# Attention and ternary feed-forward on 8 cores: opening's layer-norm factors and x loads, query order, output-tile eviction and last head's loads rearranged

**Profiler page.** How to read it: one execution, slowest core, us unless ns; L and a number is a source line. 1 busy time by engine, 2 the same in 40 slices (tenths; PEclk the granted TensorE clock), 3 DMA queues, 4 the chain that set the end, 5 groups by cost and what they waited for, 6 DMA issues and landing times.

```text
span 2332.5 us, 31342 instructions; the slowest of 8 cores (2311.5 to 2332.5 us)
## 1 busy us (share of the span) xinstructions
PE 2224.2 (95%) x10432; PEld 1026.2 (44%) x10432; DVE 1690.9 (72%) x2342; ACT 1049.6 (45%) x1205; POOL 94.3 (4%) x182
## 2 busy tenths in 40 slices
PE   4899799999999699999999999999999999999999
PEld 2443344444444244444444444444444444444444
DVE  5546576565665635688888888888888838999982
ACT  4688655454554420344444444444444325555540
POOL 0000000000000000000000000000000000000000
PEclk9999899999999799999999999999999999999999
DMA  7864464744756878344444444444434355555531
GB/s 218 196 106 116 86 98 83 115 79 75 127 100 96 122 177 213 78 71 72 71 71 71 72 71 71 72 72 73 72 71 73 73 144 111 114 110 110 116 82 46
DMA packets 192636, 232.95 MB, mean 100 GB/s; under 512 B 158688, under 2 KB 158944, under 8 KB 181088
## 3 DMA queue, kind: packets, MB, share of 16 engines
q0 software_dynamic: 25632, 136.33, 33.7%
q1 hardware_dynamic: 164256, 76.80, 14.6%
q10 hardware_dynamic: 2592, 17.83, 2.4%
HBM read 300.12 MB, written 23.07 MB: 139 GB/s over the span
## 4 chain that ended last, share of the span: by engine, by line
PE 86%; DMA 4%; issue 3%; ACT 3%; DVE 3%; SPq 0%; ACTq 0%; DVEq 0%
PE PS L1196 38%; PE PS L1228 19%; PE PS L1054 9%; PE PS L1155 7%; PE PS L1120 5%; PE PS L1111 2%; DMA xf<-x_kv 2%; PE PS L1086 2%; ACT QO L519 2%; DMA PTA<-P 1%; PE PS L1131 1%; PE PS L1207 1%; PE PS L1047 1%; ACT Apq L482 1%; DVE Mn L854 1%
## 5 line engine op out<-in xcount | busy, mean ns | idle before, releaser
L1196 PE MATMUL PS<-XT,W 128*128 128x512 bf16 x4096 | 914.9, 379 | 0.0
L1196 PEld LDWEIGHTS PS<-XT,W 128*128 128x128 bf16 x4096 | 400.8, 98 | 477.6
L1228 PE MATMUL PS<-Hb,WP 128*128 128x512 bf16 x2048 | 446.5, 382 | 0.0
L1228 PEld LDWEIGHTS PS<-Hb,WP 128*128 128x128 bf16 x2048 | 201.3, 98 | 244.9 <-issue 13.7
L482 ACT ACTIVATE A<-W 128x2048 bf16<-128x2048 bf16 x128 | 242.9, 1901 | 51.3 <-DVE W L706 36.4
L560 ACT ACTIVATE P<-PS,Mn 128x1024 bf16<-128x1024 f32 (+1 forms) x192 | 172.8, 900 | 199.1 <-DVE Mn L854 182.9
L597 ACT ACTIVATE ss<-PS 128x512 bf16<-128x512 f32 x128 | 76.4, 597 | 408.3 <-PE PS L1196 383.3
L1054 PE MATMUL PS<-XT,Wk 128*128 128x512 bf16 x1024 | 237.5, 387 | 15.8 <-ACT QO L519 15.8
L854 DVE TENSOR_REDUCE Mn<-PS 128x1 f32<-128x1024 f32 (+1 forms) x192 | 183.9, 958 | 77.2 <-PE PS L1086 63.4
L691 DVE TENSOR_TENSOR A<-A,sc 128x2048 bf16<-128x2048 bf16 x180 | 219.8, 1223 | 13.7 <-DVE sc L786 11.0
L698 DVE TENSOR_TENSOR A<-A,sc 128x2048 bf16<-128x2048 bf16 x180 | 219.6, 1221 | 0.4
(11 more groups left out here) (95 smaller groups left out, 1848.6 us busy)
## 6 DMA issues: line engine op xcount, KB each, us to landing
W<-wgu POOLq DMA_DIRECT2D x64, 1024.0 KB, 8.1
WP<-wp POOLq DMA_DIRECT2D x52, 512.0 KB, 5.6
xf<-x_kv ACTq DMA_DIRECT2D x16, 1024.0 KB, 6.8
Wv_sb<-Wv POOLq DMA_DIRECT2D x16, 512.0 KB, 13.7
Wk<-Wk POOLq DMA_DIRECT2D x16, 512.0 KB, 6.2
accd<-ast SPq DMA_DIRECT2D x16, 512.0 KB, 4.2
acc<-accd SPq DMA_DIRECT2D x16, 512.0 KB, 6.7
out<-ost SPq DMA_DIRECT2D x15, 512.0 KB, 3.1
```

Of the source, the lines that this page charges most:

```text
L1196: ii = e.matmul(bank(gb(hf) + gu), w[:, k * 256 + gu * 128:k * 256 + gu * 128 + 128], XT4[:, 0, k, hf * 512:hf * 512 + 512], start=(k == 0 ...
L1228: return e.matmul(bank(pb(db) + hf), WP[db % 3][:, c * 128:(c + 1) * 128], Hb[:, c * TQ + hf * 512:c * TQ + hf * 512 + 512], start=(c == 0 ...
```

**Starting point.**

- median of 3 runs: 2327.84 us (2326.39 to 2342.9)
- profiled execution: 2334.02 us, span of its slowest core 2332.5 us
- span of the eight cores: 2311.5 to 2332.5 us
- granted clock of the eight cores, mean: 0.978 to 0.987
- TensorE busy: 2224.2 us (95%)
- VectorE busy: 1690.9 us (72%)
- ScalarE busy: 1049.6 us (45%)
- first product with Wv, by the timeline: starts at 31.02 us
- moved by DMA between 40 and 80 us: 213 GB/s
- a tile in the opening on TensorE, by the timeline and chain: 0.9 us to turn, 3.45 us with Wv

**Reference program.**

```python
def _layernorm(x, axis=-1, eps=1e-5):
    m = jnp.mean(x, axis=axis, keepdims=True)
    v = jnp.var(x, axis=axis, keepdims=True)
    return (x - m) / jnp.sqrt(v + eps)

# x: (4, 2048, 2048) f32; Wq, Wk, Wv, Wo: (2048, 2048); 16 heads of 128
def attn(x, Wq, bq, Wk, bk, Wv, bv, Wo, bo):
    q = (x @ Wq + bq).reshape(b, h, t, dh)      # a reshape, no transpose: features and tokens mix
    k = (x @ Wk + bk).reshape(b, t, h, dh).transpose(0, 2, 3, 1)
    v = (x @ Wv + bv).reshape(b, t, h, dh).transpose(0, 2, 1, 3)
    logits = jnp.einsum('bhtd,bhds->bhts', q, k) * scale
    weights = softmax(logits + causal_mask, axis=-1)
    out = jnp.einsum('bhts,bhsd->bhtd', weights, v)
    out = out.transpose(0, 2, 1, 3).reshape(b, t, h * dh)
    return out @ Wo + bo

def ffn(x, w_gate_up, w_proj):                  # (16384, 2048), (2048, 8192)
    # ternary_quant: groups of 64, q = clip(round(w / mean|w|), -1, 1), times mean|w|
    gu = jnp.einsum('bsd,hd->bsh', x, ternary_quant(w_gate_up))
    gate, up = jnp.split(gu, 2, axis=-1)
    hn = rms_norm(silu(gate) * up)
    return jnp.einsum('bsh,dh->bsd', hn, ternary_quant(w_proj))

xn = _layernorm(x)
out = x + attn(xn, ...) + ffn(xn, w_gate_up, w_proj)
```

**Patch.** In the opening both ScalarE and VectorE handle a tile's factors in the same step as its statistics, so that tile 0 is scaled without the next tile; the load of tile n+3 is issued behind tile n-1's scaling, one step earlier than before; the first Wq loads wait for the eleventh scaled tile in place of the eighth. The view `Qv` writes the queries of a block of 128 in the order feature group (16), token instead of token, feature group, so that the eight elements of a run lie side by side; the mask follows that order. The output tiles, which now come in that order, are evicted by ScalarE with the bias and a view that puts the columns back, and VectorE adds the residual in place. ScalarE's absolute values of the first two gate/up pairs follow output tiles 4 and 8. In the last head the residual loads, Wo tiles 8 and 9 and the first pair's load are issued later.

```diff
--- before.py
+++ after.py
@@ -81,6 +81,7 @@
 PQ_AFTER = {5 + 7 * t + max(0, x - 1): [(t, x)] if x else [(t, 0), (t, 1)]
             for t in range(3) for x in (7, 6, 5, 4, 3, 2, 0)}
 
+O_ABS = {4: 0, 8: 1}
 O_REDUCE = {5: 0, 10: 1}
 O_QUANT = {7: 0, 12: 1}
 
...
@@ -326,7 +327,7 @@
                     e.dma_start(out=dst, in_=Pr[gp % 6][:, 0:n],
                                 transpose=True).then_inc(pt[gp % 6], 16)
             for db in range(16):
-                e.wait_ge(S["o_ev"], db + 1)
+                e.wait_ge(S["o_add"], db + 1)
                 e.dma_start(out=accd[db, :, :], in_=ast[db % 2][:, :]
                             ).then_inc(ac_st[db % 2], 16)
                 if db + 2 < 16:
@@ -382,7 +383,7 @@
                             ).then_inc(w_ld[(j + 1) % 4], 16)
 
             load_wv(0)
-            e.wait_ge(S["ln_xn"], 8)
+            e.wait_ge(S["ln_xn"], 11)
             load_wq(0)
             load_wq(1)
             e.wait_ge(S["ln_xn"], 13)
@@ -417,14 +418,13 @@
             for db in range(4, 8):
                 e.wait_ge(S["s_mm"], 12 * 13 + 4 * (db - 3))
                 load_wo(db)
-            e.wait_ge(S["f_mm"], LAST_KV + 1)
-            for db in range(8, 10):
-                e.wait_ge(S["s_mm"], 12 * 15 + 4 * (db - 8))
-                load_wo(db)
-            e.wait_ge(S["s_mm"], 12 * 15 + 8)
-            load_pair(0)
+            e.wait_ge(S["f_mm"], B_NO[14] + 1)
+            load_wo(8)
+            e.wait_ge(S["f_mm"], A_NO[15] + 1)
+            load_wo(9)
             for s in range(6):
                 e.wait_ge(pt[s], 16 * 32)
+            load_pair(0)
             load_wo(10)
             load_wo(11)
             load_pair(1)
@@ -485,33 +485,37 @@
             for n in range(4):
                 load_x(n)
             e.wait_ge(S["eps_set"], 2)
+            e.activation(lnc[0][:, 3:4], eps_ln[:, 0:1], AF.Sqrt)
             for n in range(18):
+                if n == 1:
+                    evict_turned(0)
                 if n < 16:
                     e.wait_ge(S["ln_st"], n + 1)
                     e.activation(lnc[n % 2][:, 0:1], mv[n % 2][:, 1:2],
                                  AF.Sqrt, bias=eps_ln[:, 0:1]
                                  ).then_inc(S["ln_sd"], 1)
-                if 2 <= n < 14:
-                    e.wait_ge(S["ln_xn"], n - 1)
-                    load_x(n + 2)
-                if 1 <= n < 17:
-                    m = n - 1
-                    e.wait_ge(S["ln_nm"], m + 1)
-                    if m >= 2:
-                        e.wait_ge(S["turn"], 2 * m - 2)
-                    e.activation(XN[m % 2][:, :], xf[m % 4][:, :], AF.Identity,
-                                 bias=lnc[m % 2][:, 2:3],
-                                 scale=lnc[m % 2][:, 1:2]
+                if 1 <= n < 13:
+                    e.wait_ge(S["ln_xn"], n)
+                    load_x(n + 3)
+                if n >= 5:
+                    evict_turned(n - 2)
+                if n < 16:
+                    e.wait_ge(S["ln_nm"], n + 1)
+                    if n >= 2:
+                        e.wait_ge(S["turn"], 2 * n - 2)
+                    e.activation(XN[n % 2][:, :], xf[n % 4][:, :], AF.Identity,
+                                 bias=lnc[n % 2][:, 2:3],
+                                 scale=lnc[n % 2][:, 1:2]
                                  ).then_inc(S["ln_xn"], 1)
-                if n >= 2:
-                    evict_turned(n - 2)
+                if n in (2, 3):
+                    evict_turned(n - 1)
                 if n >= 4:
                     evict_v0(n - 4)
             evict_v0(14)
             evict_v0(15)
             e.wait_ge(S["bq_set"], 1)
             e.wait_ge(S["cst"], 16 * 7)
-            Qv = QO[:, :].rearrange("p (b u k c) -> p u b k c", b=128, u=2,
+            Qv = QO[:, :].rearrange("p (b c u k) -> p u b k c", b=128, u=2,
                                     k=8)
             for n in range(32):
                 c8, tg = n // 4, n % 4
@@ -545,14 +549,13 @@
                 ).then_inc(S["f_ev"], 1)
 
             for h in range(NH):
-                if h == 15:
-                    e.wait_ge(S["f_mm"], LAST_KV + 1)
-                    for db in range(2):
-                        e.dma_start(out=xr[db][:, :], in_=xres[db, :, :]
-                                    ).then_inc(xr_ld[db], 16)
                 for p in range(12):
                     gp = 12 * h + p
                     i, first, n = PIECES[p]
+                    if gp == 15 * 12 + 8:
+                        for db in range(2):
+                            e.dma_start(out=xr[db][:, :], in_=xres[db, :, :]
+                                        ).then_inc(xr_ld[db], 16)
                     e.wait_ge(S["mn"], gp + 1)
                     if gp >= 6:
                         e.wait_ge(pt[gp % 6], 16 * (gp // 6))
@@ -584,10 +587,20 @@
                     if p == 9:
                         evict_pv(h, 0, A_NO[h])
             evict_pv(15, 1, B_NO[15])
-            e.wait_ge(S["o_mm"], 4)
-            for j in range(NPO):
-                absolute(unit_of_pair(j, 0))
-                absolute(unit_of_pair(j, 1))
+            for db in range(16):
+                b0 = ob(db)[0]
+                e.wait_ge(S["o_mm"], db + 1)
+                if db >= 2:
+                    e.wait_ge(ac_st[db % 2], 16 * (db // 2))
+                e.activation(
+                    ast[db % 2][:, :].rearrange("p (b s c) -> p b s c",
+                                                b=8, s=16),
+                    PS[:, b0 * 512:b0 * 512 + TQ].rearrange(
+                        "p (b c s) -> p b s c", b=8, s=16),
+                    AF.Identity, bias=bo[:, db:db + 1]).then_inc(S["o_ev"], 1)
+                if db in O_ABS:
+                    absolute(unit_of_pair(O_ABS[db], 0))
+                    absolute(unit_of_pair(O_ABS[db], 1))
 
             def silu(j, hf):
                 n = 2 * j + hf
@@ -662,20 +677,21 @@
                         e.wait_ge(S["ln_sd"], n - 1)
                     e.bn_aggr(mv[n % 2][:, :], st6[n % 2][:, :]
                               ).then_inc(S["ln_st"], 1)
-                if 1 <= n < 17:
-                    m = n - 1
-                    e.wait_ge(S["ln_sd"], m + 1)
-                    if m >= 2:
-                        e.wait_ge(S["ln_xn"], m - 1)
-                    e.reciprocal(lnc[m % 2][:, 1:2], lnc[m % 2][:, 0:1]
+                if n >= 5:
+                    evict_turned(n - 2)
+                if n < 16:
+                    e.wait_ge(S["ln_sd"], n + 1)
+                    if n >= 2:
+                        e.wait_ge(S["ln_xn"], n - 1)
+                    e.reciprocal(lnc[n % 2][:, 1:2], lnc[n % 2][:, 0:1]
                                  ).then_inc(S["ln_rs"], 1)
-                    e.wait_ge(S["ln_rs"], m + 1)
+                    e.wait_ge(S["ln_rs"], n + 1)
                     e.scalar_tensor_tensor(
-                        lnc[m % 2][:, 2:3], mv[m % 2][:, 0:1], -1.0,
-                        lnc[m % 2][:, 1:2], AL.mult, AL.mult
+                        lnc[n % 2][:, 2:3], mv[n % 2][:, 0:1], -1.0,
+                        lnc[n % 2][:, 1:2], AL.mult, AL.mult
                     ).then_inc(S["ln_nm"], 1)
-                if n >= 2:
-                    evict_turned(n - 2)
+                if n in (2, 3):
+                    evict_turned(n - 1)
             e.wait_ge(S["cst"], 16 * 7)
             e.tensor_scalar(bqs[:, :], bq[:, :], -SCL, None, AL.mult
                             ).then_inc(S["bq_set"], 1)
@@ -865,19 +881,15 @@
                         weigh(h - 1, 11)
             weigh(15, 11)
 
-            def evict_o(db):
-                b0 = ob(db)[0]
-                e.wait_ge(S["o_mm"], db + 1)
+            def add_o(db):
+                e.wait_ge(S["o_ev"], db + 1)
                 e.wait_ge(xr_ld[db % 2], 16 * (db // 2 + 1))
-                if db >= 2:
-                    e.wait_ge(ac_st[db % 2], 16 * (db // 2))
-                e.scalar_tensor_tensor(
-                    ast[db % 2][:, :], PS[:, b0 * 512:b0 * 512 + TQ],
-                    bo[:, db:db + 1], xr[db % 2][:, :], AL.add, AL.add
-                ).then_inc(S["o_ev"], 1)
+                e.tensor_tensor(ast[db % 2][:, :], ast[db % 2][:, :],
+                                xr[db % 2][:, :], AL.add
+                                ).then_inc(S["o_add"], 1)
 
             for db in range(16):
-                evict_o(db)
+                add_o(db)
                 if db in O_REDUCE:
                     reduce_pair(O_REDUCE[db])
                 if db in O_QUANT:
@@ -1274,7 +1286,8 @@
         tok = np.stack([256 * (kb // 2) + pos[kb % 2] for kb in range(16)])
         own_tok = tok[0::2].reshape(-1)
         keys = np.concatenate(pos)
-        mask = np.where(keys[None, :] > pos[0][:, None], BIG, 0.0)
+        query = (own[:, None] + 16 * sig[None, :]).reshape(-1)
+        mask = np.where(keys[None, :] > query[:, None], BIG, 0.0)
```

(2 more changed lines are left out.)

**After the run.** The edit saved 1.6% of the run time.

The changed kernel takes 2290.93 and 2291.84 us, against 2326.39 to 2342.9 us before: a ratio of 0.9839, 95% interval 0.9808 to 0.9869. Two of its four runs (2601.92 and 2656.35 us) had one half of the chip at a lowered clock, which also befell runs of the kernel before and of the experiments, and such runs are left out throughout. The profiled execution took 2290.93 us; its slowest core spans 2289.4 us (the eight: 2275.5 to 2289.4), TensorE is busy for 2210.5 us (97%), and the mean granted clock of the cores is 0.987 to 0.992.

What follows compares the result with a forecast made beforehand. The prediction took TensorE to bound the kernel, 2224.2 us busy of 2332.5. Gains of 9 us (opening), 18 (query stage) and 5 (last head) sum to 32 us, giving 2296 us, range 2279 to 2315.

Steps and rivals of the forecast that it cites:

- the opening: Before the first query product, at 112.99 us: about 12 us of slack from late x tiles, gain counted 9 us.
- the query stage: Query products up to Wk: TensorE waits for ScalarE's evictions, which eight elements side by side make cheaper; gain 18 us.
- the last head: TensorE waits 10.4 us for transposes of P beside loads now issued later; gain 5 us, the rest partly transpose latency.
- How ScalarE's time was added up: Query products: 79.5 us of evictions and 50.3 us of absolute values, claimed to exceed TensorE's 116 us.
- The products behind the wait: 64 products with Wk after the eviction wait: 16.72 us at a lowered clock, instead of 13.8.
- The output tiles through ScalarE and then VectorE: Output projection: the new path stays hidden behind TensorE's 6.9 us per tile; no gain, no loss.
- The way to a slower kernel: Query eviction stays at 2.56 us per 512 elements, strided output-tile read costs 5.1 us; about 2350 us; slower 0.04.

**Why the prediction was right, and where its terms were off.**

The forecast was 2296 us (2279 to 2315) and a gain of over 1%; the kernel took 2291 us, 1.6% less than before. The main cause is the write pattern of the query evictions: with single bf16 elements written 16 bytes apart an eviction of 128x512 took 2561 ns, with eight side by side 680 ns, and the stretch from the first query product to the first score went from 149.1 to 124.3 us in the mean over the cores. With the old query order put back alone, the eviction took 2563 ns, that stretch 148.8 us, and the mean span grew by 25.4 of the 38.2 us gained.

That the sum came so close is partly luck: the forecast gain of 32 us held 5 us too much for the opening, 7 too little for the query stage and 2 too little for the last head, and these offset each other.

- **The query stage, forecast 18 us, measured 24.8.** The forecast said that TensorE waits there for ScalarE, and that cheaper evictions end the wait. That was right: ScalarE's busy time from the first eviction to the first product with Wk fell from 112.8 to 63.4 us, and the 512 query products took 110.5 us on every core in place of 133.4 in the mean, their pace without a wait. The step that was too small subtracted the recorded waits of TensorE (15.8 us ahead of Wk) and took TensorE's own 116 us as fixed. On the profiled core the 512 products took 134.2 us with 17.9 us of waits; the other 5.8 us over 110.5 stood in the record as slower products, with a granted clock of 0.90 to 0.98 between 120 and 200 us. With the old order put back a core waited 19.8 us and took 133.2. The term should have been the stage's length, 133 us, less the 110 us that 512 products need at their full pace (sixteen in 3.45 us).
- **How ScalarE's time was added up.** The forecast set 79.5 us of evictions and 50.3 us of absolute values against TensorE's 116 us. The two rows overlap: together they are 129.8 us, but ScalarE was busy for 112.8 us, less than TensorE. That 129.8 comes near the stage's 133 is chance. What made the stage is 112.8 us of work, 12.0 us in which ScalarE waited for VectorE's ternary work, and 5.6 us in which it waited for the first products: 130.4 us from its first eviction on, and TensorE began 3.7 us earlier. The forecast had no term for the wait for VectorE; as changed it is 22.7 us and costs TensorE nothing, as ScalarE is idle for 43 us of the stage.
- **The products behind the wait, forecast 3 us of those 18, measured 1.9.** The first products with Wk, once unbroken, took 13.8 us in place of 15.7 in the mean (16.5 on the profiled core, which the forecast was read from); between the waits the granted clock had been 0.7 to 0.9.
- **The opening, forecast 9 us, measured 3.9.** Two things ate the rest. TensorE reached its first product with Wv 6.2 us earlier on one and the same core (23.74 us in place of 29.93), ahead of the first quarter of Wv, whose last load took 32.2 us to land in place of 30.1: TensorE waited 7.2 us for it, where it had waited for none before. So most of that wait is TensorE's earlier start and about 2 us of it a later load. And the last x load still took 13.07 us beside the first Wq loads; with these held until fifteen tiles were scaled it left the chain, and the first query product came at 103.5 us in place of 107.3. The forecast took all slack as one sum of bytes and did not ask which load would land last.
- **The last head, forecast 5 us, measured 7.1 in the stage of the heads, and 9.0 of the mean span when its loads alone were put back.** TensorE's wait for the transposes of P went from 10.4 us on the slowest core before (4.7 to 12.0 on the eight) to 0.7 us on every core, and with the loads put back it was 4.4 to 13.1; the forecast gave half of it to the transposes' own latency, and at most 0.7 us was. The forecast named the first gate/up pair's load among those that run beside the transposes: it was issued at 811.18 us, after the wait had ended at 805.18. That leaves the residual and two Wo loads, which were moved together.
- **The output tiles through ScalarE and then VectorE, forecast no gain and no loss: so it was, within 0.9 us.** The eviction took 1114 ns, the addition 1224 ns, of TensorE's 6.9 us per tile; TensorE waited 0.5 us once.
- **The way to a slower kernel** that the forecast named needed the new query write and the output tiles' read in steps to cost 2.56 us per 512 elements each. The query eviction took 680 ns, and the eviction that reads PSUM at 64-byte steps 557 ns per 512.

The undone parts add up in the profiled runs: 25.4 us for the query order, 3.1 for the opening, 9.0 for the last head's loads, 37.5 of the 38.2 us of the mean span. Over all runs kept they are 25.9, 4.2 and 8.5 us, together 38.6, and the kernel before has a mean span of 2319.6 us beside them, 36.7 above the changed kernel's 2282.9; so the sum is good to some 2 us. The time is that of the slowest core, and which core that is can change with each run, so single times of one kernel scatter by 6 to 15 us where three or more runs were taken.

By the Trainium skill ("Advanced Engine Details and Errata", section Memory Cachelines), SBUF works in 16-byte lines, and an access pattern that takes a new line for each element pays a penalty. The traces agree for ScalarE's writes: an eviction with one bf16 element per 16 bytes took 2561 ns, one with eight per 16 bytes 680 ns. The same section says of PSUM that every two consecutive elements should be contiguous for the best throughput; for ScalarE's f32 reads the measurement decides otherwise, as the output-tile eviction took 1114 ns at 64-byte steps, and 1114 ns too where it read such a tile without steps, with the old query order put back.

**What to carry to other kernels.**

Where one engine empties the banks that another fills, take the stage's length from the timeline and subtract the time that the filling engine needs at its full pace; here the recorded waits (17.9 us on one core) understated that difference (23.7 us), because part of the excess shows up as slow products. Do not take the emptying engine's length as the sum of its rows: here they overlapped by 17 us, and 12.0 us of waiting for a third engine stood in no row's busy time. When an output has to be in a scattered order, look at which side of the copy scatters: on ScalarE a read of f32 from PSUM at 64-byte steps cost nothing extra, and a write of single bf16 elements to SBUF made the eviction 3.8 times as long, so put the reordering on the PSUM read, or let a later stage undo it. Loads that nobody needs soon belong behind DMA transposes that TensorE needs, and a load order that brings one stage forward should be checked for the load that it pushes back and for the stage that gives the time back.

**What the hardware showed that was not expected.**

- The recorded times of neighbouring ScalarE instructions overlap. In the old order an absolute value starts 2.02 us after the start of the eviction ahead of it, which is recorded with 2.56 us; as changed it starts 0.57 us after it.
- ScalarE's 24 absolute values of 128x2048 between the query evictions are recorded with 2109 ns each in the mean with the scattered evictions (2110 with the old order put back) and 1904 ns with the new ones. The longer ones are those that start right behind a scattered eviction (2.2 us), while it still runs; those behind a wait take 1.91 us. So the difference is not time on top of the evictions' rows, as 0.5 us of each pair is in both; how the two share the engine is not settled.
- In the heads, the same program on eight cores takes from 539.4 to 552.6 us as changed, and with the Wq loads held back 3.8 us gained ahead of them were lost: three runs have mean spans of 2281.4 to 2284.7 us, against 2282.9. Not tried: loading the quarters of Wv in smaller parts between the transposes.
